# Gate logits taken from the transposed input and wider statistics products; column sums of the output weights on TensorE; input weights loaded in halves

### What is the reference?

```python
xk, xv, xr = (x * m + shift(x) * (1 - m) for m in (time_mix_k, time_mix_v, time_mix_r))
kv = (xk @ Wk.T) * (xv @ Wv.T);  r = xr @ Wr.T
state = kv_t + exp(time_decay) * state          # scan over time
o = r_t * (time_first * kv_t + state)
o = (o - mean(o)) / sqrt(var(o) + 1e-5) * ln_g + ln_b
x1 = layernorm(x + o @ Wo.T)
scores = sigmoid(x1 @ gate_w.T)                 # 8 experts
sel = top_k(scores + expert_bias, 2)
for e in range(8):                              # xe is x1 times the score where e is chosen
    acc += relu(xe @ w_up[e].T) ** 2 @ w_down[e].T
out = layernorm(x1 + acc)
```

### What does the change do?

The normalised row is x + o·Wo, less its mean, over its deviation, so the gate's product is built from parts. TensorE multiplies the transposed input by the gate in f32 (32 matmuls, `x_gate`); the columns of Wo times gate, split in a high and a low bf16 half, stand beside the column of ones in the statistics product, which becomes 17 columns wide. VectorE joins the parts with the two norms' scales in `logits0` and `logits`. The second f32 write of the normalised tile, the eight transposition rounds with their copies on ScalarE and the old gate matmuls are gone. Masks of tile t-1 now come after chunk 0 of tile t, its ranks and tables after chunk 3, one tile earlier than before.

The fold of Wo moves into tile 1. The g and b sums are f32 matmuls of TensorE with two output rows; five steps of it stand behind chunks 2 to 6, and the writing of the folded Wo behind the last chunk, on VectorE. An untransposed copy of Wo is a new input of the same size and is loaded as bf16. Wk and Wv are loaded in halves by output columns, the first input tile in four parts, and the f32 load of Wo is issued behind the input of tile 1. VectorE does the mixes in both kernels; in tile 0 the order of the k and v mixes changes.

```diff
-            def gate_round(t, m, bank):
-
-                j, half = divmod(m, 2)
-                eng.wait_ge(*at("a_x1", t, j))
-                for i in range(4):
-                    k = half * 4 + i
-                    ins = T_.transpose(P[bank][:, i * 128:(i + 1) * 128],
-                                       ZX[:, j, k * 128:(k + 1) * 128], IDF)
-                ins.then_inc(*up("p_round", t, m))
-
-            def logits(t, j):
-                eng.wait_ge(*at("a_gt", t, 2 * j + 1))
-                if t > 1 and j == 0:
-                    eng.wait_ge(*at("a_score", t - 1))
-                    eng.wait_ge(*at("v_dst", t - 1, "d"))
-                for k in range(KC):
-                    ins = T_.matmul(P[7][:, j * 8:(j + 1) * 8], GT[:, k, :],
-                                    c("gate", k * 8, k * 8 + 8),
-                                    start=(k == 0), stop=(k == KC - 1))
-                ins.then_inc(*up("p_logit", t, j))
+            def x_gate(t):
+
+                if t == 1:
+                    eng.wait_ge(sem["d_x"], 16)
+                    eng.wait_ge(sem["d_cst"], 16)
+                else:
+                    eng.wait_ge(sem["d_x"], 16 * t)
+                    eng.wait_ge(*at("v_xg", t - 1))
+                if t == 2:
+                    eng.wait_ge(*at("v_wo", KC - 1))
+                for j in range(4):
+                    for k in range(KC):
+                        ins = T_.matmul(P[6][:, j * 8:(j + 1) * 8], XT[:, k, 1 + j * 128:129 + j * 128],
+                                        c("gate", k * 8, k * 8 + 8),
+                                        start=(k == 0), stop=(k == KC - 1))
+                ins.then_inc(*up("p_xg", t))
+
+            def fold(step):
+
+                if step == "n":
+                    eng.wait_ge(sem["d_wn"], 16)
+                    eng.wait_ge(*at("v_set", "gate"))
+                    eng.wait_ge(*at("v_xg", 1))
+                    for kc in range(KC):
+                        for mc in range(KC):
+                            ins = T_.matmul(P[6][:, kc * 16:kc * 16 + 16], WNT[:, mc, kc * 128:kc * 128 + 128],
+                                            GATEB[:, mc * 16:mc * 16 + 16],
+                                            start=(mc == 0), stop=(mc == KC - 1))
+                if step in (0, 1):
+                    if step == 0:
+                        eng.wait_ge(sem["d_wo"], 16)
+                    else:
+                        eng.wait_ge(*at("v_fold", "sum"))
+                    for kc in range(KC):
+                        ins = T_.matmul(P[7 - step][0:2, :], view(CONST, CST["g"][0] + kc, [8, 2]),
+                                        WOS[:, kc, step * 512:step * 512 + 512],
+                                        start=(kc == 0), stop=(kc == KC - 1))
+                if step == "e":
+                    eng.wait_ge(*at("v_fold", "nb"))
+                    eng.wait_ge(*at("v_set", "ones"))
+                    eng.wait_ge(*at("a_sums", 0))
+                    T_.matmul(P[7][:, 0:128], ONES, NB, start=True, stop=True)
+                    ins = T_.matmul(P[7][:, 128:192], ONES, c("gate"), start=True, stop=True)
+                if step in ("mean", "bias"):
+                    if step == "mean":
+                        eng.wait_ge(*at("v_fold", "e"))
+                        eng.wait_ge(*at("a_sums", 1))
+                        eng.wait_ge(*at("v_set", "to"))
+                    else:
+                        eng.wait_ge(*at("v_o", 1, KC - 1))
+                    for n in range(2):
+                        ins = T_.matmul(P[(6 if step == "mean" else 4) + n], (TO_G if step == "mean" else TO_B)[0:2, :],
+                                        SUMS[0:2, n * 512:n * 512 + 512], start=True, stop=True)
+                ins.then_inc(*up("p_fold", step))
 
...
-                        eng.wait_ge(sem["d_wk"], 16)
+                        eng.wait_ge(sem["d_wka"], 16)
                         eng.wait_ge(*at("v_mixk", t, KC - 1))
+                    if mc == 4:
+                        eng.wait_ge(sem["d_wkb"], 16)
...
-                    if t > 1:
-                        if mc > 0:
-                            eng.wait_ge(*at("a_gt", t - 1, mc - 1))
-                        if mc in (2, 4, 6):
-                            logits(t - 1, mc // 2 - 1)
-                        gate_round(t - 1, mc, 6)
-                    if t > 2 and mc == 1:
-                        rank(t - 2)
+                    if t == 1 and 2 <= mc < 7:
+                        fold(("n", 0, 1, "e", "mean")[mc - 2])
+                    if t > 1 and mc == 2:
+                        rank(t - 1)
 
...
-                    for i, src in enumerate((O, OSQ)):
-                        for kc in range(KC):
-                            ins = T_.matmul(P[0][:, 2 * j + i:2 * j + i + 1],
-                                            src[:, kc, j * 128:(j + 1) * 128], ONEB[:, 0:1],
-                                            start=(kc == 0), stop=(kc == KC - 1))
+                    for kc in range(KC):
+                        T_.matmul(P[0][:, 32 * j:32 * j + 17], O[:, kc, j * 128:(j + 1) * 128], MB[:, kc, :],
+                                  start=(kc == 0), stop=(kc == KC - 1))
+                    for kc in range(KC):
+                        ins = T_.matmul(P[0][:, 32 * j + 17:32 * j + 18], OSQ[:, kc, j * 128:(j + 1) * 128],
+                                        ONEB[:, 0:1], start=(kc == 0), stop=(kc == KC - 1))
...
             attention(0)
-            eng.wait_ge(*at("v_acc", "b", KC - 1))
-            eng.wait_ge(*at("v_set", 0))
-            for n in range(2):
-                T_.matmul(P[4 + n], ONES, ACCG[:, n * 512:(n + 1) * 512], start=True, stop=True)
-                ins = T_.matmul(P[6 + n], ONES, ACCB[:, n * 512:(n + 1) * 512],
-                                start=True, stop=True)
-            ins.then_inc(*up("p_setup"))
-            eng.wait_ge(*at("v_wo", KC - 1))
-            eng.wait_ge(*at("a_cvec"))
+            x_gate(1)
             for t in range(1, NT):
                 attention(t)
+                if 1 < t < LAST:
+                    x_gate(t + 1)
+                if t == 1:
+                    fold("bias")
+                stats(t)
+                if t == 1:
+                    x_gate(2)
                 if t > 1:
-                    logits(t - 1, 3)
-                stats(t)
-                if t > 2:
-                    tokens(t - 2, 1, 0)
+                    tokens(t - 1, 1, 0)
                 out_proj(t)
-            rank(LAST - 1)
-            for m in range(8):
-                bank = (0, 1, 6)[m % 3]
-                if m >= 3:
-                    eng.wait_ge(*at("a_gt", LAST, m - 3))
-                elif bank == 0:
-                    eng.wait_ge(*at("v_st", LAST, "mean"))
-                    eng.wait_ge(*at("v_tok", LAST - 2))
-                gate_round(LAST, m, bank)
-                if m in (3, 5, 7):
-                    logits(LAST, m // 2 - 1)
-            logits(LAST, 3)
-            eng.wait_ge(*at("v_z", LAST, 3))
-            tokens(LAST - 1, 3, 0)
             rank(LAST)
...
-            def setup():
-                eng.wait_ge(sem["d_wo"], 16)
-                for kc in range(KC):
-                    if kc > 0:
-                        eng.wait_ge(*at("v_acc", "g", kc - 1))
-                        V.scalar_tensor_tensor(ACCG, WOS[:, kc, :], c("g", kc, kc + 1), ACCG,
-                                               ALU.mult, ALU.add).then_inc(*up("v_acc", "g", kc))
-                        eng.wait_ge(*at("v_acc", "b", kc - 1))
-                        V.scalar_tensor_tensor(ACCB, WOS[:, kc, :], c("b", kc, kc + 1), ACCB,
-                                               ALU.mult, ALU.add).then_inc(*up("v_acc", "b", kc))
-                    else:
-                        V.tensor_scalar(ACCG, WOS[:, kc, :], c("g", kc, kc + 1), None, ALU.mult
-                                        ).then_inc(*up("v_acc", "g", kc))
-                        V.tensor_scalar(ACCB, WOS[:, kc, :], c("b", kc, kc + 1), None, ALU.mult
-                                        ).then_inc(*up("v_acc", "b", kc))
-                eng.wait_ge(*at("p_setup"))
-                V.tensor_scalar(MEANW, U[2][:, :], 1.0 / C, None, ALU.mult
-                                ).then_inc(*up("v_acc", "mean"))
-                eng.wait_ge(*at("v_acc", "mean"))
-                for kc in range(KC):
-                    V.scalar_tensor_tensor(WOT[:, kc, :], WOS[:, kc, :], c("g", kc, kc + 1), MEANW,
-                                           ALU.mult, ALU.subtract).then_inc(*up("v_wo", kc))
-
+            def fold(step):
+
+                if step == "sum":
+                    eng.wait_ge(*at("p_fold", "n"))
+                    V.tensor_reduce(NSUM.rearrange("p (k e) -> p k e", k=KC),
+                                    view(U[3], 0, [16, KC], [1, 8], [8, 2]), AX.X, ALU.add
```

(196 more changed lines are left out.)

70 lines of the change are left out of this document (47 added, 23 removed).

### What does the profiler show before the change?

How to read it: one execution, slowest core, us unless ns; L and a number is a source line. 1 busy time by engine, 2 the same in 40 slices (tenths; PEclk the granted TensorE clock), 3 DMA queues, 4 the chain that set the end, 5 groups by cost and what they waited for, 6 DMA issues and landing times.

```text
span 1247.6 us, 16978 instructions; the slowest of 8 cores (1217.8 to 1247.6 us)
## 1 busy us (share of the span) xinstructions
PE 944.5 (76%) x6037; PEld 547.6 (44%) x6037; DVE 525.5 (42%) x1163; ACT 304.6 (24%) x468; POOL 263.9 (21%) x225
## 2 busy tenths in 40 slices
PE   0272769978968965539899999996989999999400
PEld 0030324543544533425445454455657667676100
DVE  5097793876865654422123213211112111121187
ACT  0010114325215215113122221212112122121066
POOL 4013040130130030041113021021121311010283
PEclk9795898989879977559999999999989999999755
DMA  9921202121101189735947969699486766300687
GB/s 254 195 38 68 69 1 94 43 102 51 34 18 51 35 139 174 143 79 87 179 87 118 188 112 167 127 168 187 94 178 111 159 130 125 86 18 18 192 260 247
DMA packets 33809, 144.21 MB, mean 116 GB/s; under 512 B 11328, under 2 KB 11456, under 8 KB 28480
## 3 DMA queue, kind: packets, MB, share of 16 engines
q0 software_dynamic: 20048, 96.64, 42.4%
q1 hardware_dynamic: 13680, 46.49, 10.8%
HBM read 428.43 MB, written 23.07 MB: 362 GB/s over the span
## 4 chain that ended last, share of the span: by engine, by line
PE 61%; DVE 13%; issue 12%; DMA 7%; ACT 3%; another core or an unknown queue 1%; POOL 1%; DVEq 1%; ACTq 0%; POOLq 0%; SPq 0%
PE U L410 22%; PE U L425 22%; PE U L228 7%; PE U L334 4%; DMA W<-wk 3%; DVE W L473 3%; DMA W<-wx,WIDX 2%; PE U L248 2%; PE U L387 2%; DVE W L482 2%; PE U L238 1%; DVE F L450 1%; ACT W L1048 1%; DVE W L514 1%
## 5 line engine op out<-in xcount | busy, mean ns | idle before, releaser
L410 PE MATMUL U<-F,W 128*128 128x128 bf16 (+2 forms) x2560 | 292.5, 277 | 11.3 <-issue 11.3
L425 PE MATMUL U<-W,F 128*128 128x512 bf16 x1280 | 286.5, 382 | 13.5 <-DMA W<-wx,WIDX 10.4
L228 PE MATMUL U<-F,W 128*128 128x512 bf16 x896 | 211.4, 397 | 67.3 <-DMA W<-wk 41.4
L410 PEld LDWEIGHTS U<-F,W 128*128 128x128 bf16 x2560 | 213.7, 100 | 90.9 <-issue 16.3
L425 PEld LDWEIGHTS U<-W,F 128*128 128x128 bf16 x1280 | 124.3, 98 | 159.8 <-issue 20.7
L1087 ACT ACTIVATE F<-U 128x512 bf16<-128x512 f32 x160 | 95.3, 597 | 347.3 <-PE U L410 308.4
L1167 POOL DMA_INDIRECT W<-wx,WIDX x80 | 79.4, 992 | 461.6 <-PE U L425 230.7
L922 DVE TENSOR_TENSOR F<-F 128x512 bf16<-128x512 bf16 x160 | 68.1, 426 | 249.6 <-ACT F L1087 247.7
L228 PEld LDWEIGHTS U<-F,W 128*128 128x128 bf16 x896 | 90.6, 102 | 179.5 <-issue 87.0
L929 DVE CAST F<-U 128x1024 bf16<-128x1024 f32 x40 | 49.0, 1225 | 244.6 <-PE U L425 222.4
L450 DVE SCALAR_TENSOR_TENSOR F<-W,CONST,F 128x512 bf16<-128x512 f32 x112 | 104.8, 947 | 13.4 <-POOL W L1136 13.4
(11 more groups left out here) (186 smaller groups left out, 603.5 us busy)
## 6 DMA issues: line engine op xcount, KB each, us to landing
W<-wx POOLq DMA_DIRECT2D x8, 2048.0 KB, 34.3
F<-xt SPq DMA_DIRECT2D x5, 2052.0 KB, 10.6
y<-F SPq DMA_DIRECT2D x40, 256.0 KB
W<-xr SPq DMA_DIRECT2D x16, 512.0 KB, 3.5
out<-W SPq DMA_DIRECT2D x16, 512.0 KB
W<-wo SPq DMA_DIRECT2D x1, 4096.0 KB, 32.5
x<-W SPq DMA_DIRECT2D x16, 256.0 KB, 2.0
F<-x POOLq DMA_DIRECT2D x1, 4096.0 KB, 18.1
```

What stands on the lines that cost most here:

```text
L228: ins = T_.matmul(P[bank], w[:, kc, mc * 128:(mc + 1) * 128], x[:, kc, :], start=(kc == 0), stop=(kc == KC - 1))
L410: ins = T_.matmul(P[q % 3][:, i * cols:(i + 1) * cols], w[:, k, (hb % 8) * 128:(hb % 8 + 1) * 128], XTT[g % 2][:, k, off:off + cols], star ...
L425: ins = T_.matmul(P[4 + 2 * (blk % 2) + half], HT[:, k, off:off + 128], w[:, k, :], start=(k == 0), stop=(k == HC - 1))
```

### What were the times without the change?

| what | us |
|---|---|
| time, median of 3 runs (1246.97 to 1248.82) | 1248.3 |
| the profiled execution, its own time | 1249.36 |
| its span, slowest core (others from 1217.8) | 1247.6 |
| TensorE / VectorE / ScalarE / GpSimd busy in the span | 944.5 / 525.5 / 304.6 / 263.9 |
| first matmuls of tile 0 end, tile 1 starts | 44.95, 132.38 |
| output products of tiles 1, 2, 3, 4 end | 203.4, 285.8, 381.1, 473.2 |
| gathered rows asked for, first expert matmuls | 540.8, 557.3 |
| mean granted TensorE clock, 160 to 240 and 490 to 560 us | 0.89, 0.50 |

### What was predicted before the run?

Limits: Wk/Wv loads and the fold at the start, VectorE's chunks in tiles 2 to 4, rounds, gate products and late masks, then expert-weight transfers, behind tile 4. Gains 22 + 8 + 21 = 51 us gave 1198 us, range 1175 to 1220.

### What happened to the run time?

The kernel now needs 1.1% less time.

The change makes the kernel a little faster: the ratio to the kernel before is 0.9885, with a 95% interval of [0.9865, 0.9906], some 14 us of 1,248. The median of its four runs, 1253.03 us, holds two disturbed ones (1271.39 and 1276.59), which the ratio leaves out, as the shortest times given for the experiments do; the other two took 1231.89 and 1234.66. The forecast was 1198 us. A gain under 2% counts as the same, to which the forecast gave a chance of 0.02.

What follows compares the result with a forecast made beforehand.

Steps and rivals of the forecast that it cites:

- The start: Tile 0 through tile 1: tile 1 starts 47 us earlier but gets longer by 25 us of exposed fold; net gain 22 us.
- tile 0 would be over near 85 us: Tile 0: VectorE works steadily from about 46 us, needs 33 us for its chunks, so tile 1 starts near 85 us.
- the fold costs 35 us in tile 1: Tile 1: f32 sums, other fold products and writing the folded Wo come to some 35 us, 25 taken as exposed.
- The late copies of Wo: Tile 1: Wo copies arrive late, TensorE stands 50 us; with the tail's gain lost, about 1256 us; chance of slower 0.04.
- Tiles 2 and 3: With masks and tables inside VectorE's chunks, tile 2 loses about 4 us and tile 3 gains about 3.
- 44 us of work: Tiles 2 to 4: VectorE was said to have 44 us of chunk work a tile.
- Tile 4: Last tile: TensorE loses rounds and old gate products, about 11 us a tile; tile 4 gains about 9 us.
- Behind tile 4: After tile 4: masks follow the norm some 28 us earlier, but gathered rows queue behind expert weights; 21 us gain counted.
- The experts: Expert stage at the end: its 690 us should only shift.

### Why was the prediction wrong?

The direction and the part behind tile 4 were right; the size was not: 1198 us with a range of 1175 to 1220 was forecast, a gain of 51 us, and the gain is 14 us (ratio 0.9885). The main cause is that the time won before tile 1 is spent inside it. TensorE starts tile 1's chunks 40.7 us earlier (91.66 against 132.38 us) and ends its output products at 204.5 us, only 2.4 earlier than before (206.8; the 203.4 us of the chain of waits is the end of the 48th of 64 products). Tile 1 went from 74.4 to 112.8 us. The second cause is tile 2, which got 13.1 us longer and not 4.

Up to the first expert matmul core 7 gained 20.5 us, 30.5 less than the 51. Of these the start misses 19.6, tile 2 9.1 and tile 3 3.2; tile 4 gave 1.7 more than forecast, and behind it 0.3 are missing. Between the slowest cores the first expert matmul moved by 16.7 us, and 2.2 of these were lost behind it.

**The start, forecast -22 us, measured -2.4.** The steps one by one:

- That tile 0 would be over near 85 us, because the halves come first and Wo stands behind them: right, 82.3 us. With the old order of loads put back alone, tile 1's output products started 19.5 to 21.5 us later. This is the part of the change that pays for the fold.
- That the fold costs 35 us in tile 1, of which 25 show: nearly right. The chunks of tile 1 take 16.9 us more (73.5 against 56.6) and the writing of the folded Wo 9.7 us, 26.6 together. With 14 of the 16 f32 sums left out, the output products started 9.3 to 11.5 us earlier, for 12.3 us of products; VectorE's chunk work alone no longer sets this tile. The statistics products, 1.9 us that stood alone before, now run while VectorE writes the folded Wo. The late copies of Wo that the forecast named as the way to 1256 us did not come true: TensorE waited for no load in front of the fold's products.
- The step that failed: the sum had no term for the new gate products of the transposed input, which stand on TensorE between the folded Wo and the output products of tile 1. There the product of tile 2 takes 13.8 us by itself, at the lower clock (granted 0.50), while TensorE had nothing else to wait for. Done directly behind tile 1's chunks instead, it let the output products start 9.8 to 10.0 us earlier. Cut to an eighth, both products together gave 9.3 to 10.2 us.
- The product of tile 1, 9.3 us, also starts the tile later than I said (91.66 and not 85). On the chip where it was cut to an eighth it was no cost: chunk 0 waited for the input of tile 2 until 95.1 us, and the first f32 sum began no earlier. In the change's own run the load of that input was issued right behind this product, 4.3 us after VectorE's last mix, so up to 4.3 us may be its cost there; that was not tried.
- The output products of tile 1 are no part of the miss: all 64 take 15.9 us, 16.1 before.

That so narrow a product is so dear goes with its type. At a granted clock of 0.50 its 64 records took 13.8 us, and 64 statistics matmuls with bf16 weights of the same 128x128, of 17 columns and of 1, took 1.9 us. Its f32 weight loads lasted 333 ns there, the bf16 ones 104, and the matmuls of 8 columns kept step with the loads. At a granted clock of 1.00, f32 loads of 128 columns lasted 190 ns and those of 2 columns, in the sums of Wo, 85 ns. How much of the price is the loads and how much the f32 product itself was not tried apart. The Trainium skill (TensorE: Matmul & The Clock Gate, "Weight-path perf modes") says that the fast weight load is used for 128 weights when the type is not FP32; the trace agrees, with 333 against 104 ns. The kernel before had as many records of f32 gate products in a tile, 64, so what the change saved there is the transposition, its copies, and their place in the order.

**Tiles 2 and 3, forecast +4 and -3 us, measured +13.1 and +0.2.** The mechanism was right: masks and tables now lie inside the chunks, which VectorE sets, and tile 2 had had none. It was undersized by 9.1 us. VectorE was busy for 57.7 us in tile 2 before and 70.1 after, 12.4 more. The masks took 6.6 us behind chunk 0 and the tables 4.9 us behind chunk 3, and I had not counted the second half of the one-hot rows, which TensorE waits for between the statistics and the output products (5.9 us, from 278.15 to 284.09 us in tile 2). Nor were the chunks 44 us of work: their operations were busy for 53.6 us in tile 2 of the kernel before, as four of them stretch beside GpSimd's additions. With places, one-hot rows and tables a tile later again, tile 2 took 84.9 to 85.1 us and not 95.5, which is the 4.9 and the 5.9 us together; but tile 4 then took 89.0 us and not 81.4. Moving the one-hot rows into the chunks instead gave nothing, 95.7 us. In tile 3 TensorE was busy for 5.2 us less (78.3 to 73.1) and the tile did not get shorter. That what TensorE lost bought nothing here follows from the traces; it was not tried by itself.

**Tile 4, forecast -9 us, measured -10.7.** Right: no mixes are left for VectorE, the rounds had set the pace, and they are gone. TensorE was busy for 10.3 us less (75.9 to 65.6).

**Behind tile 4, forecast -21 us, measured -20.7** (-17.9 between the slowest cores). Right, and nearly for the stated reason, a queue behind the expert weights; but it is not the gathered rows that queue, which landed 3.9 us after they were asked for, it is the store that they are read from. The table of indices is ready 32.9 us after the end of tile 4 and not 63.1, and then the gathered rows wait for that store: the last normalised rows reach memory 34.5 us after their store was issued, beside the expert weights (DMA share 0.95), at 521.8 us, 12 us after the table. When the tables of tile 3 were put behind tile 4 too, the first expert matmul came 57.2 and 63.2 us after the end of tile 4 on two cores, against 62.6 and 59.8: the transfers, not VectorE, set this stretch now.

**The experts, forecast as a mere shift.** Right for the slowest core: 590 us before, 591 after, from the first to the last product with w_up.

### What carries over to other kernels?

When work is taken off one engine, list every instruction that replaces it by its place in the other engine's order, the small ones too: 32 matmuls of 8 columns took 13.8 us, as they stood alone before the products that everything waited for, and 10 of these came back when they were moved. A narrow f32 product is not priced by its columns: price it from a row of the same type and weight shape. Read the end of a stage from the engine's timeline: a piece of the chain can hold 48 of 64 products. And a stretch whose transfers are full gives back a gain only down to the moment at which the last store can land.

### What did the runs show of the hardware?

The two dies of a chip differ in the expert stage at equal work: from the first to the last product with w_up it took 565 to 566 us on one (core 0 before 554.7 to 1120.0, core 7 after 536.6 to 1102.4), 586 to 591 us on the other (cores 5 and 7 before, cores 0 and 3 after). On core 7 before and core 3 after, TensorE stood 13 to 14 us of this in waits with no releaser in the profile, and the granted clock from 560 to 1100 us was 0.97; on core 0 before and core 7 after there were no such waits of note, at 0.99. The longer four were cores 4 to 7 in the kernel before and its variants, and cores 0 to 3 in four of the five recorded runs of the change, so core 7 got 44 us shorter from before to after (1247.6 to 1203.2) while the kernel gained 14. A single core's span can't be compared between such runs; its stage times up to the experts can.

A store of 256 KB that is issued while the large weight loads are under way took 34.5 us to land, against a median of 2.7. The Trainium skill (DMA: Bandwidth & Descriptors, "Queues, rings and completion order") says that a DMA engine takes turns between the queues that it has work for, packet by packet. The trace agrees: from 487.3 to 505 us the queue of the weights moved 188 packets and the queue of the stores 187, but 2.82 MB and 0.35 MB. So a small store does not slip through. At 487.3 us, when the last of the tile's four stores was issued, 496 of their 576 packets were still to move, 31 for each of the 16 engines, and each took its turn against a packet of weights eight times its size: 34.5 us are 1.1 us a turn. Fewer and larger packets for the stores, or stores issued ahead of the weights, were not tried.

VectorE operations that meet GpSimd's residual additions stretch. In tile 2 the additions stood from 257.7 to 269.4 us, and there a scan took 3.37 us and not 1.28, and three operations of 0.7 us took 2.8 each. When one-hot rows of 0.3 us were moved there, they took 2.3 and the scan 1.27, and VectorE's busy time stayed (70.7 and 70.1 us): between these two runs the stretch moved and did not grow. How much it is depends on the meeting. With the tables made a tile later, one operation of 0.7 us in tile 4 began 0.3 us before the four additions and took 10.09 us, through all of them, where it had taken 2.51, and the tile got 7.6 us longer.
